# Two edge layers of a graph network: one-hot tiles made on ScalarE, message arithmetic on GpSimd

### Which function is being tuned?

```python
# first layer (residual gated graph layer)
s2    = concat([sigmoid(edge_ftr), sigmoid(edge_ftr)])
denom = 1e-7 + segment_sum(s2, seg)
agg   = segment_sum(s2 / denom[seg] * h2[nbr], seg)      # seg, nbr: both directions of each edge
# second layer (tensor product message)
w     = (h @ W2 / 4).reshape(E, 7, 16, 8)                # h: 16 values of each edge
s_out, g_out, v_out = sums over u of (x[src], x[dst], edge_vec) with w
s_act, gates = 1.593 * tanh(s_out), 1.593 * tanh(g_out)
msg   = concat([s_act, gates[:, :, None] * v_out]) * norm[:, None]
out   = segment_sum(msg, edge_dst)
```

### What does the change do?

First layer: `eq` and `of` are made by ScalarE, as the square of a difference and then `relu(1 - square)`; VectorE keeps `oh` and `at`. The sigmoid of the next group moves to the head of ScalarE's loop body. Second layer: `of` is made in the same way by ScalarE, half a group at a time, and the five message operations go from VectorE to GpSimd, behind the four gathers of each half. A table `src_neg` is made once.

```diff
@@ first layer
+                sp.wait_ge(at_done, g + 1)
+                waited(sp, sp_tick)
+                sp.wait_ge(eq_done, g + 1)
-                sp.wait_ge(of_done, g + 1)
...
-        def matches(g, b):
+        def match_at(b):
             dve.tensor_scalar(at[b][:].rearrange("p u e -> p (u e)"), row_d[b][:], t.lane[:, 0:1], None,
                               ALU.is_equal).then_inc(at_done, 1)
-            for u in range(TILES):
-                ins_ = dve.tensor_scalar(eq[b][:, u, :], row_s[b][:, u * P:(u + 1) * P], ...
-            for u in range(TILES):
-                ins_ = dve.tensor_scalar(of[b][:, u, :], t.lanes16[:], ...
...
+        def squares(g, rows, neg):
+            for u in range(TILES):
+                ins_ = act.activation(off[:, u, :], rows(u), ACT.Square,
+                                      bias=neg[:, bass.ds(g, 1), u:u + 1].rearrange("p g u -> p (g u)"))
+            ins_.then_inc(act_step, 1)
+        def match_eq(g, b):
+            squares(g, lambda u: row_s[b][:, u * P:(u + 1) * P], t.src_neg)
+            act.wait_ge(act_step, g * 2 + 1)
+            act.activation(eq[b][:], off[:], ACT.Relu, bias=1.0, scale=-1.0).then_inc(eq_done, 1)
+        def match_of(g, b):
+            squares(g, lambda u: t.lanes16[:], t.rel_neg)
+            act.wait_ge(act_step, g * 2 + 2)
+            act.activation(of[b][:], off[:], ACT.Relu, bias=1.0, scale=-1.0).then_inc(of_done, 1)
...
+                sigmoid(g + 1, 1 - b, i + (b + 1))
                 act.wait_ge(mul_done, g + 1)
...
                 act.copy(parts[b][:, 1], rest[0][:]).then_inc(part_done[1], 1)
-                sigmoid(g + 1, 1 - b, i + (b + 1))
+                act.wait_ge(of_done, g + 1)
+                match_eq(g + 1, 1 - b)
                 act.wait_ge(rest_done[1], g + 1)
                 act.copy(parts[b][:, 2], rest[1][:]).then_inc(part_done[2], 1)
+                act.wait_ge(eq_done, g + 2)
+                match_of(g + 1, 1 - b)
@@ second layer
+        def messages(i, q):
...
+            pool.wait_ge(sum_done, i * (4 * QUAD) + (q + 1) * QUAD)
+            waited(pool, tick)
+            pool.tensor_tensor(vk[:], over(o[:, :, 2, :].unsqueeze(3), [P, QUAD, 8, 3]),
+                               over(n3.unsqueeze(2), [P, QUAD, 8, 3]), ALU.mult).then_inc(pool_step, 1)
+            pool.wait_ge(tanh_done, turn)
+            waited(pool, tick)
+            pool.wait_ge(mm_done, turn)
+            waited(pool, tick)
+            pool.tensor_tensor(msg[q % 2][:, :, 0:8], th[q % 2][:, :, 0:8], w, ALU.mult)
+            pool.tensor_tensor(gt[:], th[q % 2][:, :, 8:16], w, ALU.mult).then_inc(pool_step, 1)
+            pool.wait_ge(pool_step, i * 12 + (q * 3 + 2))
+            waited(pool, tick)
+            pool.tensor_tensor(vk[:], vk[:], o[:, :, 3:M, :].rearrange("p t k w -> p t w k"), ALU.add).then_inc(pool_step, 1)
+            pool.wait_ge(pool_step, i * 12 + (q * 3 + 3))
+            waited(pool, tick)
+            pool.tensor_tensor(msg[q % 2][:, :, 8:D].rearrange("p t (w k) -> p t w k", k=3), vk[:],
+                               over(gt[:].unsqueeze(3), [P, QUAD, 8, 3]), ALU.mult).then_inc(msg_done, 1)
...
                 for u in range(QUAD):
                     gather(ahead, u)
+                messages(i, q)
...
-                if half == 1:
-                    dve.wait_ge(mm_done, g * 2 + 2)
-                    match_of(g + 1, 1 - b)
                 contract(3)
-                w = over(t.wgain[:, g, c:c + QUAD].unsqueeze(2), [P, QUAD, 8])
...
-                dve.tensor_tensor(msg[q % 2][:, :, 8:D].rearrange("p t (w k) -> p t w k", k=3), vk[:], ...
...
                 place((q + 2) % 4, i * 4 + (q + 3))
+                act.wait_ge(mm_done, i * 4 + (q + 1))
+                act.wait_ge(of_done, i * 4 + (q + 2))
+                match_of(i * 2 + (b + 1), 1 - b, q % 2, i * 4 + (q + 3))
                 act.wait_ge(sum_done, i * (4 * QUAD) + (q + 1) * QUAD)
```

More of the change, by code:

```diff
@@ L317, in _ @@
             step(dve, dve.tensor_scalar(t.src_mid[:], t.src_all[:], -float(MID), None, ALU.add))
+            step(dve, dve.tensor_scalar(t.src_neg[:], t.src_mid[:], -1.0, None, ALU.mult))
             step(dve, dve.tensor_scalar(t.src_spill[:], t.src_all[:], -1.0, t.spill[:, 0:1], ALU.mult, ALU.add))
@@ L614, in l0_edges_windows @@
     rows_ready, rows_free, dve_step = k.sem("w0_rows"), k.sem("w0_rows_free"), k.sem("w0_dve")
+    act_step = k.sem("w0_act")
     wts, read, put, added_src = k.sem("w0_wts"), k.sem("w0_read"), k.sem("w0_put"), k.sems("w0_added_src", 4)
@@ L631, in l0_edges_windows @@
     to = [k.sb(f"w0_to{b}", [P, TILES], I32, ctx) for b in range(2)]
+    off = k.sb("w0_off", [P, TILES, P], F32, ctx)
     away = k.sb("w0_away", [P, TILES], F32, ctx)
@@ L741, in _ @@
             pick(0, c)
-        matches(0, 0)
+        match_at(0)
         with dve.Fori(0, NITER) as i:
@@ L781, in _ @@
                                   t.src_all[:, bass.ds(g, 1), :].rearrange("p g u -> p (g u)"), ALU.add).then_inc(to_done, 1)
-                dve.wait_ge(mm_done, g + 1)
-                matches(g + 1, 1 - b)
+                match_at(1 - b)
     @block.scalar
@@ L794, in sigmoid @@
                            ACT.Sigmoid).then_inc(sig_done, 1)
+        def squares(g, rows, neg):
[11 more added lines that the diff above has]
+            act.activation(of[b][:], off[:], ACT.Relu, bias=1.0, scale=-1.0).then_inc(of_done, 1)
         sigmoid(0, 0, 1)
+        match_eq(0, 0)
+        act.wait_ge(eq_done, 1)
+        match_of(0, 0)
         with act.Fori(0, NITER) as i:
@@ L1288, in l1_edges_windows @@
         k.sem("w1_turned"), k.sem("w1_turn_copied"), k.sem("w1_g"), k.sem("w1_prod"), k.sem("w1_sum"))
+    act_step, pool_step = k.sem("w1_act"), k.sem("w1_pool")
     tanh_done, msg_done, mm_done, dve_step = k.sem("w1_tanh"), k.sem("w1_msg"), k.sem("w1_mm"), k.sem("w1_dve")
@@ L1293, in l1_edges_windows @@
     HALF = M * MOUT * MUL // 2
-    Q_STEPS = 4
+    Q_STEPS = 1
     idx = [k.sb(f"w1_idx{b}", [P, TILES], I32, ctx) for b in range(2)]
@@ L1305, in l1_edges_windows @@
     featT = [k.sb(f"w1_featT{i}", [P, QUAD * P], F32, ctx) for i in range(2)]
+    off = k.sb("w1_off", [P, QUAD, P], F32, ctx)
     prod = [k.sb(f"w1_prod{i}", [P, 2, HALF // MUL, MUL], F32, ctx) for i in range(QUAD)]
@@ L1353, in gather @@
                 in_offset=bass.IndirectOffsetOnAxis(ap=idx[b][:, c:c + 1], axis=0)).then_inc(gathered[q], 16)
+        def messages(i, q):
+            g, c = i * 2 + q // 2, QUAD * (q % 2)
+            turn = i * 4 + (q + 1)
+            w = over(t.wgain[:, g, c:c + QUAD].unsqueeze(2), [P, QUAD, 8])
+            n3 = t.nvec[:, g, :].rearrange("p (u i) -> p u i", i=3)[:, c:c + QUAD, :]
+            o = out[q % 2]
+            pool.wait_ge(sum_done, i * (4 * QUAD) + (q + 1) * QUAD)
[15 more added lines that the diff above has]
+                               over(gt[:].unsqueeze(3), [P, QUAD, 8, 3]), ALU.mult).then_inc(msg_done, 1)
         pool.dma_start(rows_of(t.l1_dst), blank(t.zero, D)).then_inc(added, 16)
@@ L1411, in match_at @@
                               ALU.is_equal).then_inc(at_done, 1)
[L1413 to L1419, removed]
         first = [0]
@@ L1428, in _ @@
         match_at(0, 0, 1)
-        match_of(0, 0)
         dots(0, 0, 0, 16 * QUAD, 1, first_step)
@@ L1450, in contract @@
                     n = i * (4 * QUAD) + (q * QUAD + u)
+                    if u == 0:
+                        dve.wait_ge(mm_done, i * 4 + (q + 1))
                     dve.wait_ge(prod_done, n + 1)
@@ L1511, in turn, with match_of @@
             act.copy(featT[nth % 2][0:FEAT], p_turn[0:FEAT, :]).then_inc(turn_copied, 1)
+        def match_of(g, b, half, n):
+            for u in range(half * QUAD, half * QUAD + QUAD):
+                ins_ = act.activation(off[:, u - half * QUAD, :], t.iota_f[:], ACT.Square,
+                                      bias=t.rel_neg[:, bass.ds(g, 1), u:u + 1].rearrange("p g u -> p (g u)"))
+            ins_.then_inc(act_step, 1)
+            act.wait_ge(act_step, n)
+            act.activation(of[b][:, half * QUAD:half * QUAD + QUAD, :], off[:], ACT.Relu, bias=1.0,
+                           scale=-1.0).then_inc(of_done, 1)
+        match_of(0, 0, 0, 1)
+        act.wait_ge(of_done, 1)
+        match_of(0, 0, 1, 2)
         place(0, 1)
@@ L1590, in _ @@
                 if q % 2 == 0:
-                    pe.wait_ge(of_done, i * 2 + (b + 1))
+                    pe.wait_ge(of_done, i * 4 + (2 * b + 2))
                     pe.wait_ge(rows_ready, i * 2 + (b + 1))
@@ L2951, in program @@
         t.rel_f, t.src_mid, t.src_spill = (k.sb(name, [P, NGL, TILES]) for name in ("rel_f", "src_mid", "src_spill"))
+        t.src_neg = k.sb("src_neg", [P, NGL, TILES])
         t.src_all = k.sb("src_all", [P, NGL, TILES], I32)
```

### Where does the old version spend its time?

How to read it: one execution, slowest core, us unless ns; L and a number is a source line. 1 busy time by engine, 2 the same in 40 slices (tenths; PEclk the granted TensorE clock), 3 DMA queues, 4 the chain that set the end, 5 groups by cost and what they waited for, 6 DMA issues and landing times. The chain is left out here.

```text
span 4205.4 us, 92185 instructions
## 1 busy us (share of the span) xinstructions
PE 2917.0 (69%) x31194; PEld 2068.0 (49%) x31194; DVE 3204.3 (76%) x7054; ACT 1214.5 (29%) x1767; POOL 2094.5 (50%) x1599
## 2 busy tenths in 40 slices
PE   3688788877088878787878277773588886577734
PEld 3677677767044544444444277772122221455532
DVE  2799999999388888888888376762699997455533
ACT  1122222222011111121111011111455554687811
POOL 0488888888133443344334188882666665011100
PEclk9988988998588888888888598885899998788855
DMA  3544444444411111111111654442422223433310
GB/s 39 102 60 60 60 60 60 62 62 57 67 18 20 18 21 20 20 18 20 20 21 18 63 74 69 69 66 25 69 66 61 66 65 52 114 86 89 89 37 5
DMA packets 415710, 217.50 MB, mean 52 GB/s; under 512 B 328872, under 2 KB 364552, under 8 KB 415636
## 3 DMA queue, kind: packets, MB, share of 16 engines
q1 hardware_dynamic: 281060, 167.00, 16.5%
q0 software_dynamic: 134608, 50.03, 15.0%
HBM read 174.64 MB, written 42.21 MB: 52 GB/s over the span
## 5 line engine op out<-in xcount | busy, mean ns | idle before, releaser
L706 POOL DMA_INDIRECT l_src<-w_rows_s,w_to x416 | 767.6, 1845 | 160.6 <-issue 106.0
L1561 PE MATMUL w_pg<-w_wa,w_featT 128*128 128x384 f32 x1672 | 744.6, 585 | 1.6 <-ACT w_featT L1511 0.7
L838 PE MATMUL w_p_g<-h2p,w_oh 128*128 128x96 bf16 x10600 | 552.7, 219 | 171.7 <-DVE w_oh L720 171.7
L838 PEld LDWEIGHTS w_p_g<-h2p,w_oh 128*128 128x128 bf16 x10600 | 528.1, 106 | 207.5 <-DVE w_oh L720 206.2
L720 DVE TENSOR_SCALAR w_oh<-w_row_s,node_id 128x1024 bf16<-128x1024 f16 x1325 | 549.0, 481 | 9.2 <-DMA w_emb<-in_embU 9.2
L2304 POOL DMA_INDIRECT m_xg<-t_x,m_idx x432 | 407.9, 944 | 273.4 <-DMA m_row<-in_dst_idx 144.5
L2354 DVE TENSOR_REDUCE m_red<-m_ps 128x1 f32<-128x1024 f32 x416 | 494.3, 1219 | 14.2 <-issue 8.9
L1445 DVE TENSOR_TENSOR w_prod<-w_pg,hid 128x768 f32<-128x768 f32 x416 | 395.8, 951 | 108.9 <-PE w_pg L1561 100.9
L1351 POOL DMA_INDIRECT w_xg<-t_x,w_idx x424 | 407.7, 962 | 136.2 <-issue 133.8
L1850 POOL DMA_INDIRECT l_src<-w_rows,w_to x208 | 400.3, 1925 | 105.8 <-issue 55.8
L1561 PEld LDWEIGHTS w_pg<-w_wa,w_featT 128*128 128x128 f32 x1672 | 347.8, 227 | 187.7 <-issue 65.8
(11 more groups left out here) (300 smaller groups left out, 4071.4 us busy)
## 6 DMA issues: line engine op xcount, KB each, us to landing
m_row<-in_dst_idx SPq DMA_DIRECT2D x55, 512.0 KB
w_row_s<-src_row SPq DMA_DIRECT2D x108, 256.0 KB
w_row_d<-dst_rel SPq DMA_DIRECT2D x108, 256.0 KB
w_row<-in_dst_idx SPq DMA_DIRECT2D x54, 512.0 KB
w_row<-dst_rel SPq DMA_DIRECT2D x54, 256.0 KB
w_feat<-in_edge_feat SPq DMA_DIRECT2D x54, 128.0 KB
m_xg<-t_x,m_idx POOLq DMA_INDIRECT x432, 2.4
l_dst<-w_rows POOLq DMA_DIRECT2D x52, 132.0 KB, 3.2
```

The lines of the kernel that those rows point to most:

```text
L706: pool.indirect_dma_start(out=t.l0_src[n][:], out_offset=bass.IndirectOffsetOnAxis(ap=to[b][:, u:u + 1], axis=0), in_=rows_s[b][:, u, :], ...
L838: mm = pe.matmul(p_g[b][:, u, :], oh[c][:, j, u * P:(u + 1) * P], t.h2p[:, c * BC + j].rearrange("p a d -> p (a d)"), start=False, stop=False)
L1561: mm = pe.matmul(p_g[u % 2][:, h, 0:HALF], featT[nth % 2][:, u * P:(u + 1) * P], wa[:, 3 * h:3 * h + 3].rearrange("k m w c -> k (m w c)"), ...
```

### What were the times without the change?

| What | Value |
|---|---|
| median of 3 runs | 4211.62 us |
| profiled execution, its time | 4207.02 us |
| profiled execution, its span | 4205.4 us |
| TensorE matmuls busy | 2917.0 us (69%) |
| TensorE weight loads busy | 2068.0 us (49%) |
| VectorE busy | 3204.3 us (76%) |
| ScalarE busy | 1214.5 us (29%) |
| GpSimd busy | 2094.5 us (50%) |
| mean granted TensorE clock | 0.839 |

### Did it help?

Change in run time: +0.3%.

The kernel after takes 4222.68 us (median of 19 runs, 4207.92 to 4227.75) against 4209.56 us before (19 runs, 4187.97 to 4222.31). The ratio is 1.003, 95% interval 1.0019 to 1.0041: about 13 us slower. The profiled execution after took 4212.59 us, at the low end of its runs.

The account below looks back on a forecast made before the run. It took VectorE, with GpSimd right beside it, to bound the first layer, and TensorE's wait for messages the second. Gains of 13 us and 25 us (`of` less slower messages) made 38 us, so 4174 us, range 4090 to 4290.

Parts of the forecast that it names:

- the first layer: First layer: dropping `eq` and `of` from VectorE gains only 13 us, since GpSimd's DMAs stand beside it at 16.8 us a group.
- the sum tile: Second layer, path on which TensorE waits for messages: `of` goes away once a group, 1.65 us, 86 us over 52 groups.
- the message term: Second layer: message chain stays on the path, on GpSimd; at 1.5 times VectorE's duration, 25 of the 86 us remain gained.
- VectorE's saved message time is slack: Second layer: VectorE's time saved on messages gains nothing, since its next-but-one product waits for TensorE anyway.
- The rival for a slower kernel: Second layer: GpSimd operations cost three times VectorE's, or gathers finish late; 2.3 us a half, about 4350 us; slower 0.35.

### Why was the prediction wrong?

The forecast was 4174 us, faster; the time is 4222.68 us, inside the range of 4090 to 4290 us and on the other side of before. That it lies inside the range is luck: the forecast added up 13 us gained in the first layer, 86 by the sum tile `of` and about 60 lost by the messages, where the runs show 66, 93 and 174, and the misses partly cancel.

The main cause of the outcome is the second layer's message arithmetic on GpSimd. With those five operations alone put back on VectorE, and everything else of the change kept, the kernel took 4049.71 us and the second layer's loop (first to last message sum) 1055 us instead of 1230: they cost 174 us, more than the 66 us of the first layer and the 93 us of the sum tile together (a loss of 15 us by the loops, 13 us by the medians).

**The step that failed: the size of the message term.** The forecast took the five operations to last 1.5 times as long on GpSimd as on VectorE, so 0.58 us more a half, about 60 us in all. The factor was a midpoint between two bounds, with no row behind it, and it happened to be right for the operations themselves; GpSimd's five in the kernel after (mean ns) are

```profile
L1396 POOL TENSOR_TENSOR w_vk<-w_vk,w_out 128x96 f32<-128x96 f32 x104 | 45.0, 433 | 19.1 <-POOL w_gt L1393 19.1
...
L1393 POOL TENSOR_TENSOR w_gt<-w_th,wgain 128x32 f32<-128x32 f32 x104 | 40.2, 386 | 0.0
...
L1399 POOL TENSOR_TENSOR w_msg<-w_vk,w_gt 128x96 f32<-128x96 f32 x104 | 37.5, 361 | 19.1 <-POOL w_vk L1396 19.1
...
L1386 POOL TENSOR_TENSOR w_vk<-w_out,nvec 128x96 f32<-128x96 f32 x104 | 36.4, 350 | 278.8 <-DVE w_out L1493 278.8
...
L1392 POOL TENSOR_TENSOR w_msg<-w_th,wgain 128x32 f32<-128x32 f32 x104 | 25.0, 240 | 2.4
```

together 1.77 us against 1.16 us on VectorE (0.259, 0.271, 0.192, 0.184 and 0.258). The Trainium skill, "GPSIMD Engine Reference", section 4.1 "Engine selection", advises VectorE for elementwise work and calls GpSimd about twice as slow with two inputs; the trace agrees in direction, with 1.5 times at these sizes. Two things were left out of the sum. The chain has to start on the other engine and wait twice for its own results (0.26 us from the contraction's end in one half read from the timeline; 19.1 us over 104 halves, 0.18 us each, ahead of each of two operations): from the last contraction's end to the message sum it grew by 1.02 us a half, from 1.47 with the messages on VectorE to 2.49 us, 105 us over 103 halves, of which the operations themselves are 0.61 us a half (1.77 - 1.16). And the rest of a half took 0.67 us longer, 69 us in all, at a mean granted clock of 0.79 instead of 0.84.

**The clock wasn't in the sum at all.** Behind the wait for the messages TensorE's granted clock stood at 0.50 in nearly every half (102 of 103, within 2 us of the sum's start), and in one of them four matmuls of the next products took 2.91 us where four such matmuls took 1.54 us at 1.00 in the kernel before. With three otherwise useless matmuls ahead of that wait the clock stayed at 0.98 and the kernel took 4046.47 us, with the messages still on GpSimd: the second layer's loop came down by 176 us. That includes what the lower clock cost before the change as well (0.84 there), so the 105 and 69 us above are not the separate prices of the chain and the clock. The Trainium skill, "TensorE: Matmul & The Clock Gate", Part 1, says that a gate sets the array's clock by how busy the engine has been; the trace agrees, with 0.79 against 0.98 on the same products.

**The sum tile: right.** It was forecast at 86 us. Taking it off VectorE was worth 93 us with the messages on VectorE (1148.7 to 1055.3 us) and 120 us with them on GpSimd (1350.1 to 1229.6 us).

**VectorE's saved message time is slack: right for the kernel as changed.** The forecast counted nothing for the 1.16 us a half that VectorE no longer spends on messages. Its wait for TensorE's products grew from 100.9 to 397.6 us, so the time was not used. That is at a clock of 0.79; with the added matmuls, at 0.98, the time from the sum to the last contraction fell from 9.44 to 7.51 us a half, less than the 8.77 us with the messages on VectorE, so there the freed time may have counted; no run separates it from the faster matmuls.

**The rival for a slower kernel: right in direction, by another way.** It asked for operations three times as long, or for gathers that aren't finished in time, at 2.3 us a half. Neither came: the operations were 1.5 times as long, and GpSimd waited for the contraction 278.8 us in all. The messages cost 1.69 us a half by the chain and what runs behind it.

**First layer: mis-sized, 13 us forecast, 66 measured.** The step was that GpSimd's eight DMAs of 1.845 us and their issue make a floor of 16.8 us a group. They are no floor: after, they lasted 1.680 us and a group took 15.92 us; and with half of them left out the kernel before still took 16.97 us a group instead of 17.22, with VectorE as busy as ever (198.00 of 200 us). VectorE bounded the group. Of its 3.1 us that went to ScalarE 1.3 came off the group; the rest turned into new waits, of which the trace shows VectorE's reduction of the fetched rows waiting 46.5 us in all for TensorE, where it waited for nothing before. That the path through ScalarE's bf16 parts and TensorE sets the new 15.92 us is argued, not shown; the runs show only that leaving out half of GpSimd's DMAs takes 0.2 us off it. TensorE's granted clock rose from 0.90 to 1.00 in this layer; what that alone brought wasn't tried.

### What carries over to other kernels?

Time saved on a busy engine counts only as far as the path through the other engines lets it: split an offload into its parts and ask of each whether it is on the path (here the tile was, and gained 93 us) or in the chain that another engine waits for (here the messages were, and cost 174 us). Where TensorE waits in every turn of a loop, a longer wait can cost more than itself, because of the matmuls that run at the lower clock behind it: here 1.02 us more in the chain came with 0.67 us more behind it. Read the granted clock of that stretch before the change, and price both. An engine without idle time isn't therefore the bound: take half of its work away and see.

### What was not expected of the hardware?

Added work made the kernel faster: three matmuls of 128x384 in each half, whose results nobody reads, took the second layer's loop from 1230 to 1054 us, with the granted clock at 0.98 instead of 0.79. TensorE's idle time ahead of the message sum was at most 2.43 us in every half of the loop after, and the clock still fell in nearly all of them. The indirect DMA's time on GpSimd isn't constant for one form: with the same sizes its mean was 1845 ns before, 1680 ns after, and 2079 ns between 200 and 900 us with half of the DMAs left out of the kernel before. VectorE's one-hot tile `at` in turn took 795 ns (mean) where one of these DMAs ran beside it all along (38 of 40 in the kernel before, 200 to 900 us) and 480 ns where none did (all 41 with half of the DMAs left out). The longest DMAs there, 3.3 us, ran beside the tiles `oh` and `of` on VectorE. So the two engines' work goes with each other's length; the runs don't show by what means.
